# Longer rings for normalised tiles, incoming blocks and target rows in the expert stages of a two-layer transformer kernel

### What is the reference?

```python
x = x + 0.5 * _L0_ffn_ref(_layernorm(x), ...)
x = x + _L0_attn_ref(_layernorm(x), ...)
x = x + 0.5 * _L0_ffn_ref(_layernorm(x), ...)
x = x + 0.5 * _L1_ffn_ref(_layernorm(x), ...)   # ffn1a
x = x + _L1_attn_ref(_layernorm(x), ...)
x = x + 0.5 * _L1_ffn_ref(_layernorm(x), ...)   # ffn1b

def _L1_ffn_ref(u, ...):          # 2 shared and 8 routed experts, 128 -> 512 -> 128
    h_s = _experts_mlp(u, g_shared, W1_s, b1_s, W2_s, b2_s).sum(axis=-2)
    scores = jax.nn.sigmoid(u @ centroids)
    gpk, i_topk = jax.lax.top_k(scores, 2)
    gk = gpk / scores.sum(axis=-1, keepdims=True)
    routed_all = _experts_mlp(u, g_routed, W1_r, b1_r, W2_r, b2_r)
    routed_topk = jnp.take_along_axis(routed_all, i_topk[..., None], axis=2)
    return u + h_s + (gk[..., None] * routed_topk).sum(axis=-2)
```

### Which lines change?

Three rings in `expert_stage` get lengths of their own.

- `xs`, the normalised tiles: nine slots (`XS_RING`) instead of the six of `X_RING`. The rings of the transposed tiles (`xTh`, `xTl`) keep six. `normalise`, the scatters, the reads by `turn` and the writes of token number and expert go by the new length, and there are nine semaphores `scattered`.
- `x_in`, the incoming blocks: four slots instead of three, with four semaphores `lines_in`.
- `out_row`, the target rows: six slots (`OUT_RING`) instead of the three of `ROW_RING`. `targets(j)` waits for the answers of block j - 6 instead of j - 3. `y_rows` and the semaphores `answered` stay at three.

Each engine issues the same instructions in the same order as before. Three things differ in number or shape: the clearing of `xs` behind the channels covers 36 groups instead of 24, SP waits for nine semaphores instead of six before the first block, and GpSimd clears four semaphores more at the end of each stage (50 instead of 46).

```diff
-    X_RING, IN_RING, W_RING, ROW_RING = 6, 3, 3, 3
+    X_RING, XS_RING, IN_RING, W_RING, ROW_RING, OUT_RING = 6, 9, 4, 3, 3, 6
...
-        xs = sb("xs", [P, X_RING, G, LINE])
+        xs = sb("xs", [P, XS_RING, G, LINE])
...
-        out_row = sb("out_row", [P, ROW_RING, G], U32)
+        out_row = sb("out_row", [P, OUT_RING, G], U32)
...
-        scattered = [sem(f"scattered{k}") for k in range(X_RING)]
+        scattered = [sem(f"scattered{k}") for k in range(XS_RING)]
...
-                for k in range(X_RING):
-                    sp.wait_ge(scattered[k], len(range(k, S, X_RING)) * 2 * G * 16)
+                for k in range(XS_RING):
+                    sp.wait_ge(scattered[k], len(range(k, S, XS_RING)) * 2 * G * 16)
...
-                                    in_=xs[:, r % X_RING, t, :], in_offset=None,
+                                    in_=xs[:, r % XS_RING, t, :], in_offset=None,
                                     bounds_check=E_R * ex.REGION - 1, oob_is_err=False
-                                ).then_inc(scattered[r % X_RING], 16)
+                                ).then_inc(scattered[r % XS_RING], 16)
...
-                    if r >= X_RING:
-                        act.wait_ge(scattered[r % X_RING], (r // X_RING) * 2 * G * 16)
+                    if r >= XS_RING:
+                        act.wait_ge(scattered[r % XS_RING], (r // XS_RING) * 2 * G * 16)
...
                     dve.wait_ge(lines_in[j % IN_RING], 16 * (j // IN_RING + 1))
-                    if j >= ROW_RING:
-                        dve.wait_ge(answered[j % ROW_RING], (j // ROW_RING) * G * 16)
+                    if j >= OUT_RING:
+                        dve.wait_ge(answered[j % ROW_RING], ((j - OUT_RING) // ROW_RING + 1) * G * 16)
...
-                    dve.tensor_tensor(out_row[:, j % ROW_RING, :], target[:, 2, :], target[:, 1, :],
+                    dve.tensor_tensor(out_row[:, j % OUT_RING, :], target[:, 2, :], target[:, 1, :],
                                       ALU.add).then_inc(target_ready, 1)
```

More of the change, by code:

```diff
@@ L1291, in answer @@
                             out=ex.answers[:, :],
-                            out_offset=bass.IndirectOffsetOnAxis(ap=out_row[:, j % ROW_RING, t:t + 1], axis=0),
+                            out_offset=bass.IndirectOffsetOnAxis(ap=out_row[:, j % OUT_RING, t:t + 1], axis=0),
                             in_=y_rows[:, j % ROW_RING, t, :], in_offset=None,
@@ L1311, in normalise @@
                     act.wait_ge(shift_ready, r + 1)
-                    if r >= X_RING:
-                        act.wait_ge(scattered[r % X_RING], (r // X_RING) * 2 * G * 16)
+                    if r >= XS_RING:
+                        act.wait_ge(scattered[r % XS_RING], (r // XS_RING) * 2 * G * 16)
                     for t in range(G):
-                        last = act.activation(xs[:, r % X_RING, t, 0:D], m.x[:, m.first + r * G + t, :], ACT.Identity,
+                        last = act.activation(xs[:, r % XS_RING, t, 0:D], m.x[:, m.first + r * G + t, :], ACT.Identity,
                                               scale=inv[:, r, 1, t:t + 1], bias=shift[:, r, t:t + 1])
@@ L1403, in turn @@
                         pe.wait_ge(xTl_ready, q)
-                    lines = xs[:, q % X_RING] if q < S else x_in[:, (q - S) % IN_RING]
+                    lines = xs[:, q % XS_RING] if q < S else x_in[:, (q - S) % IN_RING]
                     for t in range(G):
@@ L1576, in best_two @@
                         half = slice((r % 2) * G, (r % 2) * G + G)
-                        dve.tensor_copy(xs[:, r % X_RING, :, D], ex.token[:, r * G:(r + 1) * G])
-                        dve.tensor_copy(xs[:, r % X_RING, :, D + 1], best[:, half, 1])
+                        dve.tensor_copy(xs[:, r % XS_RING, :, D], ex.token[:, r * G:(r + 1) * G])
+                        dve.tensor_copy(xs[:, r % XS_RING, :, D + 1], best[:, half, 1])
                     dve.drain()
```

### What did one profiled run look like?

How to read it: one execution, slowest core, us unless ns; L and a number is a source line. 1 busy time by engine, 2 the same in 40 slices (tenths; PEclk the granted TensorE clock), 3 DMA queues, 4 the chain that set the end, 5 groups by cost and what they waited for, 6 DMA issues and landing times. The chain is left out here.

```text
span 2776.3 us, 50795 instructions
## 1 busy us (share of the span) xinstructions
PE 2284.9 (82%) x14828; PEld 1682.9 (61%) x14828; DVE 1964.2 (71%) x5225; ACT 1446.4 (52%) x2918; POOL 1258.7 (45%) x1094
## 2 busy tenths in 40 slices
PE   6559998999899896768898989488987889898990
PEld 5425555555555554756776777367776667677770
DVE  6766676676676665778786766368887877776775
ACT  4205454454554554756665656355553767565660
POOL 3242322231231222527773555457775387645551
PEclk8759999999999998888899999789999888999995
DMA  2022122122212213411125656310100011356656
GB/s 66 15 36 35 25 36 36 26 31 34 33 25 36 37 25 81 159 54 35 43 73 181 215 205 214 103 31 23 30 15 22 22 39 42 127 187 213 213 198 182
DMA packets 140590, 222.36 MB, mean 80 GB/s; under 512 B 21326, under 2 KB 100992, under 8 KB 129883
## 3 DMA queue, kind: packets, MB, share of 16 engines
q1 hardware_dynamic: 122203, 185.46, 24.7%
q0 software_dynamic: 18176, 34.14, 3.6%
HBM read 136.75 MB, written 57.32 MB: 70 GB/s over the span
## 5 line engine op out<-in xcount | busy, mean ns | idle before, releaser
L955 DVE TENSOR_REDUCE attn_rowmax<-psum 128x1 f32<-128x512 f32 (+3 forms) x748 | 457.5, 637 | 262.0 <-PE psum L796 259.2
L740 ACT ACTIVATE attn_probs<-psum 128x512 f32<-128x512 f32 (+1 forms) x704 | 385.2, 560 | 463.8 <-PE psum L859 453.6
L794 PE MATMUL psum<-attn_ks,attn_qs 72*128 72x512 bf16 (+3 forms) x1088 | 314.0, 324 | 32.5 <-DVE attn_rowmax L955 25.9
L857 PE MATMUL psum<-attn_qs,attn_ks 75*128 75x512 bf16 (+3 forms) x1024 | 290.5, 316 | 32.1 <-issue 19.7
L1290 POOL DMA_INDIRECT experts_answers<-ffn1a_y_rows,ffn1a_out_row x156 | 156.1, 1001 | 150.9 <-ACT ffn1a_y_rows L1360 110.8
L796 PE MATMUL psum<-attn_mask_qk,attn_ident_b 128*128 128x128 bf16 x1088 | 224.0, 231 | 0.0
L1290 POOL DMA_INDIRECT experts_answers<-ffn1b_y_rows,ffn1b_out_row x156 | 154.3, 989 | 147.7 <-ACT ffn1b_y_rows L1360 109.9
L655 POOL TENSOR_TENSOR attn_rstd<-attn_var_eps,minus_half 128x4 f32<-128x4 f32 x18 | 18.3, 1018 | 423.7 <-DVE attn_var_eps L932 423.7
L859 PE MATMUL psum<-attn_mask_kq,attn_ident_b 128*128 128x128 bf16 x1024 | 206.3, 226 | 0.0
L794 PEld LDWEIGHTS psum<-attn_ks,attn_qs 72*128 72x128 bf16 x1088 | 112.6, 103 | 135.2 <-DVE attn_rowmax L955 82.4
L1658 DVE TENSOR_TENSOR ffn1a_hl<-ffn1a_h,ffn1a_hh 128x1024 fp32r<-128x1024 f32 x142 | 174.0, 1225 | 11.3 <-issue 0.9
(11 more groups left out here) (425 smaller groups left out, 6447.7 us busy)
## 6 DMA issues: line engine op xcount, KB each, us to landing
ffn1a_w_ring<-experts_packed SPq DMA_DIRECT2D x39, 1026.5 KB, 5.1
ffn1b_w_ring<-experts_packed SPq DMA_DIRECT2D x39, 1026.5 KB, 5.1
attn_qs<-attn_qparts SPq DMA_DIRECT2D x216, 64.0 KB
attn_ks<-attn_kparts SPq DMA_DIRECT2D x216, 64.0 KB
ffn1a_x_in<-experts_slots SPq DMA_DIRECT2D x39, 264.0 KB, 4.8
ffn1b_x_in<-experts_slots SPq DMA_DIRECT2D x39, 264.0 KB, 4.8
gla_answers<-experts_answers SPq DMA_DIRECT2D x32, 256.0 KB, 3.1
ffn1b_h<-experts_answers SPq DMA_DIRECT2D x16, 512.0 KB, 5.5
```

What stands on the lines that cost most here:

```text
L740: act.activation(probs[:, slot_of(j), 0:n], ps_exp[j % 2][:, 0:n], ACT.Exp, scale=SCALE).then_inc(exp_ready, 1)
L794: pe.matmul(out, qs[k][0:K_QK, 4 * g + hh, qt * P:(qt + 1) * P], ks[k][0:K_QK, 4 * g + hh, 0:n_keys], start=True, stop=False)
L857: pe.matmul(out, ks[k][:, 4 * g + hh, kt * P:(kt + 1) * P], qs[k][:, 4 * g + hh, kt * P:N], start=True, stop=False)
L955: dve.tensor_reduce(rowmax[:, NT - 1 - w, h:h + len(heads)], score_bank(n, j)[:, 0:len(heads) * width_of(w)].rearrange("p (a c) -> p a c", ...
```

### How long did it take before?

| | us |
|---|---|
| median of three runs | 2770.93 |
| the three runs | 2770.93, 2780.2, 2768.09 |
| the profiled execution | 2778.27 |
| its span, first to last instruction | 2776.3 |
| shared part of ffn1a, in the span | 1196 to 1470 |
| routed part of ffn1a | 1470 to 1775 |
| shared part of ffn1b | 2150 to 2419 |
| routed part of ffn1b | 2419 to 2706 |

### What was expected?

GpSimd's scatters bound the shared parts, TensorE and block landings the routed ones. Gains of 5.2 (ffn1a scatters), 4.5 (ffn1b) and 1.5 us (blocks) sum to 11.2, from 2770.93 to 2759.7 us; own range 2756 to 2764, 8-in-10 range 2744 to 2771.

### What happened to the run time?

New time over old: 0.993, so faster.

The changed kernel takes 2750.99 us (median of 6 runs, 2745.1 to 2756.09); the kernel before, run on the same chip beside it, takes 2766.64 (6 runs, 2764.9 to 2780.2). The ratio is 0.993, with a 95% interval of 0.991 to 0.9949: faster by 0.5 to 0.9%. The medians differ by 15.7 us. The profiled execution took 2753.61 us, with a span of 2751.6; that of before had a span of 2776.3. Two profiled executions differ by more than the kernels do (single runs of one kernel spread over 10 to 32 us), so the profile is read for where the time went inside a stage, and the runs for how much.

A forecast was written before the change was run, and what follows sets the result against it.

The forecast's parts named there:

- The likeliest case: Whole kernel: 11.2 us gained, 2759.7 us, -0.40%; chance 0.55.
- rival (1): Routed part: SP's waits for `target_ready` are on the path, adding 15.9 us to the scatters' 9.7, 2745.3 us; chance 0.12.
- The scatters bound the shared part: Shared part: GpSimd's issue of scatters bounds it, with 8.4 us of holes in ffn1a; closing holes gains 7.5 and 6.8 us.
- The term of contention: Scatters slowed by denser VectorE work (L1658): 2.3 us taken off each stage's gain, bounds 1.1 and 6.8 us.
- rival (2): Shared part: density of VectorE work slows all scatters; only 0.7 and 1.5 us left, 2768.7 us; chance 0.20.
- How far compute advances: Shared part: without `normalise`'s waits for scatters, compute ends about 20 us earlier, near 1447 instead of 1467.
- VectorE at 92%: Shared part, 1262 to 1400: VectorE's work at 92% busy instead of 78% takes 117.7 us instead of 138.
- The routed rings: Routed part: `target_ready` wait off the path, worth 0; earlier fetch of block 3 gains 1.5 us in all (0 to 3).
- TensorE's waits for blocks: Routed part: they stay at 30 to 33 us after the change; a fall to 20 would mean rival (1) holds.
- A ring of four cannot prefetch behind the weights: SP, routed part: block j+1 is fetched behind weights j, which wait for block j-3's output, so cannot run further ahead.
- Rivals (3): Shared part: another wait (`shift_ready`) holds `normalise`, the holes stay, only 1.5 us come, 2769.4 us; chance 0.08.
- rival (4): Routed part's start: TensorE's longer pause lengthens the 1.2 GHz stretch; 33 us more each stage gives 2792.7 us; chance 0.05.

The follow-up runs named there:

- run 4: The changed kernel once more with no edit, on the chip of the first three follow-ups: 2746.94 us, ratio to the kernel before 0.994.
- run 1: The changed kernel with only the ring of nine for `xs`, blocks and target rows back at three: 2752.65 us, ratio to before 0.9952.
- run 5: The changed kernel with seven slots for normalised tiles (`xs`) instead of nine: 2748.2 us, ratio to before 0.9935.
- run 2: The changed kernel with only the rings of four (blocks) and six (target rows), `xs` back at six: 2764.78 us, ratio to before 1.0007.
- run 3: The changed kernel with SP issuing the fetch of block j+1 ahead of weights j instead of behind: 2702.86 us, ratio to before 0.9792.

### Why was the prediction right, and where it was not?

**The likeliest case came, but larger than its own terms allow.** Forecast 11.2 us, -0.40%; measured 15.7 us by the medians and 17.9 by those of run 4, -0.5 to -0.9% by the interval of the ratio, which leaves out -0.40%. The forecast's own range ends at 2756 us; with the bounds of its terms, 1.1 us of contention a stage and 3 us at the blocks, the most that it could give is 15.1 us. Only the wide range, drawn down to 2744 for the sake of rival (1), which did not come true, holds the measured time with room to spare. The other end, 2764, does not follow from the bounds: with 6.8 us of contention in each stage 0.7 us would be left, some 2770. Of the 8.7 us between the forecast of 2759.7 and the measured 2750.99, 4.3 are of the kernel before, whose median was 2770.93 in three runs and is 2766.64 in six. Of the gain the ring of nine gives 12.2 (run 1), against 9.7 forecast for it. Where the rest comes from is not shown.

**The scatters bound the shared part: shown.** The 37.9 and 35.5 us of the earlier trace rows would have been a gain of 73 us. Both went and the first fetch came 7.0 us earlier in ffn1a and 6.3 in ffn1b (from 213.2 to 206.1 and from 212.5 to 206.2 us behind the first scatter, rounded). In ffn1a 0.8 us of this lie between the last scatter and the fetch (4.0 us before, 3.2 after) and are not of the holes. In run 5 compute ends 3.3 us later and the fetch comes 0.6 us later.

**The term of contention was mis-sized: 2.3 us a stage taken, about 1 measured.** The scatters' time from first to last shrank from 210.1 to 203.8 us in ffn1a, 6.3 of the 7.5 us of closed holes, and from 210.2 to 203.8 in ffn1b, 6.4 of 6.8. Here are GpSimd's groups, 1257 to 1468, of the kernel before (busy us, mean ns, idle before):

```profile
L1279 POOL DMA_INDIRECT experts_slots<-ffn1a_xs,ffn1a_rows x128 | 152.7, 1193 | 46.1 <-issue 37.6 <-DVE ffn1a_rows L1597 8.4
L1269 POOL TENSOR_TENSOR ffn1a_inv<-ffn1a_var_eps,minus_half 128x8 f32<-128x8 f32 x8 | 13.1, 1658 | 6.1 <-DVE ffn1a_var_eps L1523 6.1
```

and of the changed one, 1257 to 1467:

```profile
L1279 POOL DMA_INDIRECT experts_slots<-ffn1a_xs,ffn1a_rows x128 | 153.6, 1200 | 38.5 <-issue 38.5
L1269 POOL TENSOR_TENSOR ffn1a_inv<-ffn1a_var_eps,minus_half 128x8 f32<-128x8 f32 x8 | 13.4, 1693 | 6.1 <-DVE ffn1a_var_eps L1523 6.1
```

Idle 7.6 less, scatters 0.9 more, `inverse` 0.3 more: 6.4 net. The lower bound of the prediction, 1.1 us by a count of fixed work, was the right value, and the 6.8 of rival (2) (density) is out. Scatters longer than 1.3 us number 39 of 128 in ffn1a and 41 in ffn1b, in both kernels, though the changed one has VectorE busy for more of the time. The single instructions of the traces say why the count holds. Every one of these 160 overlaps an L1658. In 202 cases L1658 was running when the scatter started, and all of them ended 0.84 to 0.92 us after L1658 did, however much of it was left (0.14 to 1.11 us): the scatter stands until L1658 is over. The 1.60 us of the earlier trace rows is only the commonest such case. The 29 scatters that overlap a cast (L1656) and no L1658 take 0.97 to 1.00 us, which answers what the prediction left open: the casts cost nothing here. With 1.1 in each stage the sum would have been 13.6. That I took more than the bound to which the argument itself pointed was the mistake.

**How far compute advances: 20 us forecast, 13.9 measured.** The step "VectorE at 92%" failed in its size. In 1262 to 1381 of the changed kernel it is busy 104.16 of 119 us, 88%; the 108.28 us of work of the earlier trace rows at that rate take 123.7 us in place of 138, an advance of 14.3. The direction held: VectorE is next late, as `normalise` now waits for its `rms`. The size cost nothing, since 7.5 us are enough.

**The routed rings: right that the wait isn't on the path, its small term unresolved.** Run 2 gives them a ratio of 1.0007 (0.9984 to 1.003) alone, so rival (1) with its 15.9 us is out. On top of the ring of nine they give 5.7 us by the medians (2752.65 to 2746.94), with intervals of the two ratios that overlap (0.9925 to 0.998, 0.992 to 0.996). The forecast of 1.5 us (0 to 3) is excluded by neither; nor is any value up to about 4, and a gain that the routed rings give only beside the larger `xs` ring isn't excluded. What they do not change is the landing: from the weights' issue to the block's landing the median is 6.1 and 6.0 us in the kernel before, 6.0 and 6.0 in the changed one, while the mean gap between the two issues fell from 1.42 to 1.20 us. This is the pair of issues of the earlier trace rows, over a whole stage. The late issues alone say it more sharply: in the kernel before and in run 1 the trace has 13 landings behind a gap of over 2 us (2.1 to 2.7), 5.4 to 6.4 us after the weights' issue, with a median of 6.0.

**TensorE's waits for blocks: 30 to 33 us forecast, and 30.7 came, but of other parts.** The 33.0 us of the earlier trace rows hold 6.5 before block 0, which the prediction did not set apart; that wait grew to 13.4, since compute ends sooner, and the waits behind block 0 fell from 26.5 to 17.3 (19.5 in run 4). By the prediction's own test a fall to 20 speaks for rival (1). It was a bad test: the total hides the fall behind block 0, and that fall proves nothing either, as run 2 has 18.1 and gains nothing. From block 0 to 38 the profiles with rings of four and six in the old order take 269.1 us in the mean (eight stages, 264.8 to 273.9), those with rings of three 271.9 (four stages, 270.3 to 274.6): 2.8 us a stage, with a spread of single stages larger than that.

**A ring of four cannot prefetch behind the weights: shown by run 3.** That sentence of the prediction named what bounds the blocks. With the order turned around, the same rings give 44 us. The change enlarged the ring that the queue's order kept from being used.

**Rivals (3) and (4).** No wait of `normalise` for `shift_ready` holds the scatters: the holes are closed. TensorE's pause grew to 13 us and the stretch at 0.50 behind it stayed at 7 us; that compute ended only 13.9 us earlier made the pause shorter than the 20 us that rival (4) counted on, so a longer one was not tried.

### What carries over to other kernels?

A wait that a wider ring removes is worth what is late next: look for the chain that ends the stage (here GpSimd's 128 scatters) and credit only the holes that the wait leaves in it, not the wait. Before widening a ring of transfers, read what stands ahead of the fetch on its queue: a load that waits for its own slot holds the prefetch back whatever the ring's size, and changing places was worth about two and a half times the whole change (44.1 against 17.9 us). But the same exchange puts the load behind the fetch's waits, so it needs the slot more that makes these waits short: 2% faster with four, 2.5% slower with three.

### What did the runs show of the hardware?

GpSimd's indirect scatters take 0.97 us each. One that starts while VectorE's subtraction with two inputs in the core's memory (L1658, 1.225 us) is running ends 0.84 to 0.92 us after that is over (202 cases in the traces of before and after), so it takes up to 1.95 us, and 1.60 in the commonest case. VectorE's casts, with one input, leave it at 0.97 to 1.00 us (29 cases). What is lost goes by the number of these subtractions, not by how densely they come: 39 long ones of 128 in both kernels, and 0.9 us more in all when 8.4 us of holes closed.

A block's fetch that is queued behind weights lands about 6.0 us (median) after the weights' issue, whether it is itself issued 1.2 us behind them or 2.1 to 2.7. Issued 5.3 us ahead of them (run 3), it is never waited for behind block 0.
